# A six-layer network on eight cores: the last layer's first filters made two phases earlier, constants loaded a phase ahead, evictions in neighbouring runs, and the phases' openings reordered

## The chip, the cores and the metric

One Trainium2 chip; the program runs on 8 of its cores at once. The metric is device time in microseconds (us) of the slowest core, the median of several executions. A profiled execution of the same program gives the trace, which is that of the slowest core; it has a time of its own.

## What is computed

The input x is 32 images of 32x32 pixels with 64 channels, float32. In the reference, cut to what matters:

```
x = x + conv(gn(x))       # per image: softmax attention over 4 kernels, mixed 3x3 kernel, batch norm, relu
x = x + fourier(gn(x))    # 16 modes along height and width, 64x64 complex matrices, inverse, 64->256->64, layer norm
t = tokens(x)             # 32 sequences of 1024 tokens, 64 channels
t = t + gauss(ln(t))      # softmax over keys of exp(-|q - k|^2), values, per sequence
t = t + recurrence(ln(t)) # W.x, batch norm over ALL sequences, y_t = sigmoid(wx_t + V y_(t-1))
t = t + causal(ln(t))     # 4 heads, causal softmax attention
t = t + stu(ln(t))        # causal FFT convolution:
def _compute_spectral(u, sigma, phi, Mpp, Mpm):
    U_plus, U_minus = _stu_conv(phi, u, 4096)          # u with each of 16 filters phi
    s = sigma ** 0.25
    return einsum('btkd,k,kde->bte', U_plus, s, Mpp) + einsum('btkd,k,kde->bte', U_minus, s, Mpm)
```

Of four versions of the last layer's weights (for 1, 1/2, 1/4 and 1/8 of the sequence) a hard gate, an argmax over four logits, selects one. So the last layer is a causal convolution with 64x64 matrices of filters: for each frequency a 64x64 complex matrix, a sum of 16 (twice) weight matrices times the filters' spectra.

## The kernel before

Everything is written out by hand: each engine's program is a block of Python in which the order of the code is the order of the instructions, and semaphores, counted up by one engine and waited for by another, tie the engines together. A phase is one function with one block for all engines; it ends in a barrier, and no instruction of the next phase, a DMA neither, is issued before it. No scheduler moves anything. SyncE (SP) issues all DMAs, in the order of its program; "PEq", "SPq" in rows are an engine's sequencer. TensorE (PE) multiplies a weight tile that is loaded first (PEld) by moving columns; results stand in PSUM, eight banks of 512 values in 128 partitions, and an eviction is a copy from PSUM to SBUF by VectorE (DVE) or ScalarE (ACT). POOL (GpSimd) does powers, squares and fills.

The batch norm of the recurrence needs all 32 sequences, so every core does the first two phases for all 32 images, its own four first, and only from the recurrence on are there four sequences per core (`OWN` = 4). Times of the phases stand in the table below.

- `conv_fourier_phase`: 16 pairs of images, software-pipelined (`step(q, e)` for pair q in buffers e). Before the loop stands an opening for pairs 0 and 1 that lines up all engines: image statistics and `image_norm`, sums of the kernels' taps (`tap_sum`, L844), the softmax over kernels (`attention` on PE, `scores`, `mixture`, `exponentials`, `weights`), the mix of the four 3x3 kernels (`kernel`, L713, nine instructions for a pair), the convolution, relu (`relu`, L535), residual. `conv_w` (0.79 MB) is one of seven `first_loads`, which SP issues after the statistics' input and two images of pair 0. At the phase's end POOL and VectorE do the layer norm of the last two images in four steps each: times 1/std, times ln_g, plus ln_b, add (`norm_steps`, L275).
- `gauss_attention_phase`: 32 samples. Its constants are loaded at its start. PE does for each sample 32 score products and as many products of exponentials and values; ScalarE, which has two exponentials for each, keeps step with it. VectorE and PE fit in between: the norms of sample m + 2 (`begin`: sum over channels L1300 and centring L1301; `sum_squares`, `normalise` L1314), its projections (`project`, `project_keys`, `transposed`, `projected`, `keys`), the norms as rows for the scores (`norms`), output and division (`take_output`, `divide`, L1350) and the moments for the batch norm. Two more things run along: `set_weights` (the gate and sigma^0.25, samples 3 to 6) and `mix_filters` (L1419), which forms `w_mats`, for each partition (32 filters, real and imaginary) a 64x64 matrix of weights, as sixteen multiply-adds over 1024 values each, at the end of samples 8 to 23. Their input comes in four loads of 2 MB.
- `recurrence_phase`: the scan as sweeps to a fixed point, over `wx` (in the partitions two groups, 2 x 1024 values). In gaps between the sweeps PE computes `w_psi`, the spectra of the last layer's filters, eight 128x128 copies on VectorE (L1704), and `w_psi_top` for the highest frequency.
- `causal_attention_phase`: first constants, casts and fills; then for samples 0 and 1 the opening: transposes of y, layer norm, keys and queries split into three bf16 parts (the parts are written to DRAM and read back stacked, `bounce` and `stack`), and `row_scores`, 48 of them for sample 0 (four heads, up to 1024 keys), each followed by a maximum on VectorE (L2334); then a loop over the samples in a table's order.
- `convolution_phase`: frequencies in five groups of filters, `GROUPS = ((0, 1), (1, 1), (2, 2), (4, 2), (6, 2))` (first block of frequencies and number of blocks, out of eight). For a group PE makes the 64x64 matrices (`make`, L2534: weights `w_mats`, moving columns `w_psi`), DVE and ACT evict the made banks (`take_part`, L2597: 512 values, read as they stand in PSUM, written every 256 bytes), and PE multiplies (`multiply`, L2551) each frequency's matrix with the input's spectra, lags i = 0..7 with 8 - i blocks of 4 samples, so 4 x (8 - i) columns in one run. Between the makes of group 0 it transforms the four samples (`transform`, L2570, two halves each, `take_spectra` L2605 evicts each in three copies) and computes the highest frequency with 64 products of 8 columns (`g_top`, L2579). Two banks for each half are to be filled by the makes, one for each half is for the transforms.
- `synthesis_phase`: staging (L2722), inverse transform, output.

## Time and profile before

| | |
|---|---|
| median of 3 runs | 1870.27 us (1865.05 to 1871.9) |
| profiled execution, its own time | 1867.49 us |
| span of its slowest core, the traced one (core 4) | 1865.7 us (others from 1854.1) |
| PE, DVE, ACT, POOL busy | 1664.0 (89%), 1187.9 (64%), 1072.7 (57%), 550.7 (30%) |
| mean granted clock of PE, all cores | 0.938 to 0.944 |
| first phase | 0 to 653.5 us, first step at 56.4 |
| Gauss phase | 653.5 to 1341.3; between its first exponential at 684.8 and 1330.3 PE is busy 637.1 of 645.5 us |
| recurrence phase | 1341.3 to 1403.4 |
| causal phase | 1403.4 to 1675.6; row scores of sample 0 from 1446.9 |
| convolution phase | 1675.6 to 1844.5 |
| synthesis phase | 1844.5 to 1865.7 |

How to read it: the whole is a chain of six phases with a barrier between each two, so what is cut from one phase's length is cut from the span. Busy time is that of one core. The granted clock is the share of TensorE's full clock, 2.4 GHz; 0.50 is 1.2 GHz. The phases' edges are the first instructions of each in the timeline.

### The profile page before, as it was taken

To read this page: it belongs to the slowest core of one execution; us is meant where nothing else is said; L and a number is where in the kernel's file an instruction comes from. 1 tells how busy PE (TensorE), PEld (TensorE's weight loads), DVE (VectorE), ACT (ScalarE), POOL (GpSimd) and SP (SyncE) were. 2 spreads that over 40 slices of the span, in tenths; PEclk is the share of its full clock that TensorE was granted. 3 is DMA by queue.
4 is the path that set the end of the run, shared out by engine and by line. 5 is a ranking of instruction groups with operands and counts; after the bars stand their busy time and mean duration, and the time that the engine had idled before them with its cause. 6 is when DMAs were issued, how large, how long until landed. Compare 5 with 4: busy or idle time off the path is not lost. (4 is left out here: it accounts for less than half of the span.)

```text
span 1865.7 us, 44074 instructions; the slowest of 8 cores (1854.1 to 1865.7 us)
## 1 busy us (share of the span) xinstructions
PE 1664.0 (89%) x19114; PEld 945.0 (51%) x19114; DVE 1187.9 (64%) x2381; ACT 1072.7 (57%) x1422; POOL 550.7 (30%) x428
## 2 busy tenths in 40 slices
PE   2999999999999559999999999999593899979998
PEld 1666666667666323333333333333251245548896
DVE  4677777677776446777777777776313767425663
ACT  1455555555555328777877887887431056645663
POOL 0034433433443433444443443443203201010000
PEclk9999999999999869999999999999895589987999
DMA  6332342233220011200001110000004322000001
GB/s 175 86 73 67 69 106 63 67 87 89 61 67 19 23 31 37 93 33 12 18 12 57 34 40 13 18 12 6 4 1 81 63 53 53 2 1 3 4 5 29
DMA packets 77068, 82.39 MB, mean 44 GB/s; under 512 B 54716, under 2 KB 57532, under 8 KB 75836
## 3 DMA queue, kind: packets, MB, share of 16 engines
q1 hardware_dynamic: 76872, 79.54, 17.6%
q8 instruction: 152, 2.49, 0.6%
q14 instruction: 44, 0.36, 0.1%
HBM read 65.79 MB, written 13.73 MB: 43 GB/s over the span
## 5 line engine op out<-in xcount | busy, mean ns | idle before, releaser
L1267 ACT ACTIVATE b_e<-b_scores,b_k 128x1024 f32<-128x1024 f32 x256 | 270.7, 1107 | 165.1 <-PE b_scores L1191 163.8
L1191 PE MATMUL b_scores<-b_qa,b_ka 64*128 64x512 f32 x1024 | 256.0, 618 | 2.3 <-DVE b_k L1339 2.3
L1276 ACT ACTIVATE b_e<-b_e 128x2048 f32<-128x2048 f32 x128 | 244.7, 1911 | 10.4
L1198 PE MATMUL b_attn<-b_e,b_xn 128*64 128x512 f32 x1024 | 247.9, 605 | 1.5 <-ACT b_e L1276 1.5
L1056 POOL TENSOR_TENSOR b_st<-b_st,b_minus_half 128x8 f32<-128x8 f32 x64 | 105.0, 1641 | 179.7 <-DVE b_st L1307 179.7
L1198 PEld LDWEIGHTS b_attn<-b_e,b_xn 128*64 128x64 f32 x1024 | 62.1, 136 | 172.0 <-issue 141.5
L1191 PEld LDWEIGHTS b_scores<-b_qa,b_ka 64*128 64x128 f32 x1024 | 88.6, 187 | 110.1 <-issue 101.8
L2334 DVE TENSOR_REDUCE c_top<-c_rows 128x1 f32<-128x512 f32 (+3 forms) x192 | 102.1, 554 | 49.5 <-PE c_rows L2007 30.8
L2227 ACT ACTIVATE c_p<-c_keys 128x512 f32<-128x512 f32 (+3 forms) x192 | 89.9, 491 | 69.2 <-PE c_keys L2026 43.7
L2597 DVE COPY g_filt<-g_made 128x512 f32<-128x512 f32 x64 | 79.5, 1322 | 62.7 <-PE g_made L2534 62.5
L244 POOL TENSOR_TENSOR a_st<-a_st,a_minus_half 128x2 f32<-128x2 f32 x32 | 22.5, 703 | 323.3 <-DVE a_st L754 246.6
L2597 ACT COPY g_filt<-g_made 128x512 f32<-128x512 f32 x64 | 79.8, 1354 | 58.8 <-PE g_made L2534 58.2
L1060 POOL TENSOR_TENSOR b_qk<-b_qk 128x1024 f32<-128x1024 f32 x32 | 60.6, 1893 | 123.1 <-DVE b_qk L1327 123.1
L1051 POOL TENSOR_TENSOR b_sqr<-b_cen 128x512 f32<-128x512 f32 x64 | 66.5, 1039 | 93.7 <-DVE b_cen L1301 93.7
L304 PE MATMUL a_ps<-a_image,a_mixed_w 128*64 128x512 f32 x384 | 91.4, 609 | 1.2 <-DVE a_sm L687 1.2
L2004 PE MATMUL c_rows<-c_ks,c_qs 96*128 96x512 bf16 (+3 forms) x192 | 74.9, 395 | 12.5 <-DMA c_ks<-bounce_scratch 5.8
L2534 PE MATMUL g_made<-w_psi,w_mats 64*64 64x128 f32 (+1 forms) x2560 | 71.1, 263 | 14.4 <-PEq L85 7.9
L573 ACT COPY a_ft<-a_ps 64x512 f32<-64x512 f32 x64 | 37.0, 578 | 71.7 <-PE a_ps L382 71.0
L1314 DVE TENSOR_TENSOR b_xn<-b_cen,b_st 128x512 f32<-128x512 f32 (+1 forms) x64 | 66.9, 1045 | 17.5 <-POOL b_st L1056 17.5
L584 ACT ACTIVATE a_big<-a_ps,a_b 128x512 f32<-128x512 f32 x64 | 44.0, 687 | 53.8 <-PE a_ps L413 53.8
L251 POOL TENSOR_TENSOR a_ln<-a_ln,a_minus_half 128x8 f32<-128x8 f32 x30 | 49.3, 1644 | 77.1 <-DVE a_ln L812 77.1
L2534 PEld LDWEIGHTS g_made<-w_psi,w_mats 64*64 64x64 f32 x2560 | 62.5, 144 | 18.6 <-issue 12.8
(359 smaller groups left out, 3495.2 us busy)
## 6 DMA issues: line engine op xcount, KB each, us to landing
a_image<-xp_dram SPq DMA_DIRECT2D x64, 289.0 KB, 7.5
a_xs<-xc_dram SPq DMA_DIRECT2D x16, 512.0 KB, 6.6
a_xr<-x_dram SPq DMA_DIRECT2D x32, 256.0 KB, 9.2
x_scratch<-a_x SPq DMA_DIRECT2D x32, 256.0 KB, 3.0
b_x2in<-x_scratch SPq DMA_DIRECT2D x32, 256.0 KB, 2.7
b_m_in<-stu_m_dram SPq DMA_DIRECT2D x4, 2048.0 KB, 9.0
bounce_scratch<-c_parts SPq DMA_DIRECT2D x8, 384.0 KB, 4.2
c_qs<-bounce_scratch SPq DMA_DIRECT2D x24, 128.0 KB, 4.8
```

The costliest lines, as they stand in the source:

```text
L304: pe.matmul(ps1[yp * C:(yp + 1) * C, s, 0:512], mixed_w[:, e, s * COLUMNS + t * C:s * COLUMNS + (t + 1) * C], image[:, 2 * e + s, yp:yp + ...
L1056: pool.tensor_tensor(st[k][:, 2], st[k][:, 3], minus_half.ap(), ALU.pow).then_inc(S[f"rstd{k}"], 1)
L1191: t = pe.matmul(scores[:, kb % 2, h * HT:(h + 1) * HT], ka[rows, m % 2, kb * P:(kb + 1) * P], qa[rows, m % 2, :], start=True, stop=True)
L1198: t = pe.matmul(attn[h * C:(h + 1) * C, m % 2, :], xn[:, m % 3, token_block(kb), :], e2[:, kb % 4, h * HT:(h + 1) * HT], start=(kb == 0), ...
L1267: act.activation(e1[:, kb % 4], scores[:, kb % 2], ACT.Exp, bias=k2[:, m % 2, kb * 32:kb * 32 + 1]).then_inc(S["e1"], 1)
L1276: act.activation(e2[:, pair], e1[:, pair], ACT.Exp).then_inc(S["e2"], 2)
L1314: dve.tensor_tensor(out, cen[k][:, :, from_channel:C], per_tile(st[k][:, 2], C - from_channel), ALU.mult)\
L2004: t = pe.matmul(rows_ps[:, n % 2, 0:hi - lo], qs[0:R, slot, h, qb * P:(qb + 1) * P], ks[0:R, slot, h, lo:hi], start=True, stop=not diagonal)
L2227: act.activation(p[:, (g % 2) * H + h, 0:hi - lo], keys_ps[:, n % 2, 0:hi - lo], ACT.Exp).then_inc(S["e"], 1)
L2334: dve.tensor_reduce(top[:, lo // 512, h * KB + qb:h * KB + qb + 1], rows_ps[:, n % 2, 0:hi - lo], X, ALU.max, negate=True)\
L2534: t = pe.matmul(made_tile(g, n, par)[to:to + C, x], mats[rows, q * eq + x, :], psi[rows, par, :, first * FB // 2:first * FB // 2 + half], ...
L2597: copy(filters(g)[:, par, :, :, q * eq:(q + 1) * eq].rearrange("p i f x -> p x i f"), made_tile(g, n, par))\
```

## The change

The arithmetic is the same. What is done where is changed in every phase:

- First phase. The statistics' input, the six small constants and `conv_w` (with a semaphore of its own) are issued before the images. On VectorE the statistics' variance and norm come before the tap sums. On PE, ACT and DVE pair 1's attention and kernel mixes come after pair 0's convolution instead of before. At the end, `last_steps`: VectorE multiplies the last two images' centred values by ln_g and adds ln_b to the residual while POOL does the powers, which leaves two steps for POOL and two for VectorE.
- The Gauss phase's constants and its first two inputs are loaded in the first phase, in SP's program at pair 5, into tiles of a class `Gauss` that lives through both.
- Gauss phase. `begin` is split: the sum over channels comes before `divide`, the centring (`begin_centre`) after it; `set_weights` and `mix_filters` move from the end of a sample to between `keys` and `moments`; the filters' input comes in 16 loads of 0.5 MB.
- `wx`, `gram`, `phis`, `basis` and the causal phase's `p` share one tile, which makes room.
- Recurrence phase: loads the causal phase's constants and the first t3, casts them on VectorE, and fills its tiles on POOL.
- Causal phase: PE makes the filters of group 0 here, eight `make(q)` of 32 products, three in the opening of each of samples 0 and 1 and two behind; ScalarE evicts them (16 copies) in `take_part`. The 64 products for the highest frequency follow, two behind each of the first 32 row scores of sample 0; ScalarE copies them once.
- Convolution phase: begins with eight transforms, into four banks; then group 1 is made and group 0 multiplied. The spectra lie as `[P, NF, 2, OWN, NBLK]` instead of `[P, NF, 2, NBLK, OWN]`: a product's moving columns and its output are now four runs of 8 - i values. All evictions of made filters and spectra write neighbouring runs (4 or 8 values) and read PSUM with strides, where before they read in a row and wrote with strides.

The core of the diff, first SP in the first phase:

```diff
-            load(0, 0)
+            load_statistics(0, 0)
             for dst, src in first_loads:
                 sp.dma_start(dst.ap(), d[src]).then_inc(first_consts, 16)
+            sp.dma_start(conv_w.ap(), d["conv_w"]).then_inc(kernels_loaded, 16)
+            load(0, 0)
...
+                if q == 5:
+                    for dst, src in gauss.loads:
+                        sp.dma_start(dst.ap(), d[src]).then_inc(next_loaded, 16)
```

PE in the first phase:

```diff
-            group_means(1, 1)
             pe.wait_ge(S["sm_in"], 1)
-            attention(1, 1)
-            pe.wait_ge(S["sm_in"], 2)
-            pe.wait_ge(S["var1"], 2)
+            pe.wait_ge(S["var1"], 1)
             for s in range(2):
                 convolution(0, 0, s)
             last_row(0, 0)
+            group_means(1, 1)
...
             y_transposes(0, 0)
+            attention(1, 1)
+            pe.wait_ge(S["sm_in"], 2)
             x1_transposes(0, 0)
```

VectorE at the end of the first phase:

```diff
+            for s in range(2):
+                centred, home = last_steps(s)[0][0], last_steps(s)[1][0]
+                dve.tensor_tensor(centred, centred, ln_g.ap().unsqueeze(1).broadcast_to([P, NT, C]), ALU.mult).then_inc(last_scaled, 1)
+                dve.tensor_tensor(home, home, ln_b.ap().unsqueeze(1).broadcast_to([P, NT, C]), ALU.add).then_inc(last_scaled, 1)
```

VectorE in the loop of the Gauss phase:

```diff
                     divide(m - 1)
+                if start:
+                    begin_centre(m + 2)
                 if not last:
                     keys(m + 1)
+                if m < FIRST_PIECE:
+                    set_weights(m)
+                elif m < FIRST_PIECE + PIECES * SETS:
+                    mix_filters(m - FIRST_PIECE)
                 if m >= 2:
                     moments(m - 2)
...
-                if m < FIRST_PIECE:
-                    set_weights(m)
-                elif m < FIRST_PIECE + PIECES * SETS:
-                    mix_filters((m - FIRST_PIECE) // SETS, (m - FIRST_PIECE) % SETS)
```

PE in the causal phase:

```diff
+            def make(q):
+                if q >= 2:
+                    pe.wait_ge(S["made_taken"], 2 * (q - 1))
+                for x in range(8):
+                    for par in range(2):
+                        for part in range(2):
+                            rows, to = slice(part * C, (part + 1) * C), (part + par) % 2 * C
+                            t = pe.matmul(made_tile(q, par)[to:to + C, x], w.mats[rows, q * 8 + x, :],
+                                          w.psi[rows, par, :, 0:FB // 2], start=True, stop=True)
+                t.then_inc(S["made"], 1)
...
                     row_scores(-1, 0, r, h)
+                    n = r * H + h
+                    if n == 0:
+                        pe.wait_ge(S["made_taken"], 16)
+                    if n < C // 2:
+                        top_frequency(2 * n)
+                        top_frequency(2 * n + 1)
```

ScalarE in the causal phase:

```diff
+            def take_part(q):
+                act.wait_ge(S["made"], q + 1)
+                for par in range(2):
+                    act.copy(filters[:, par, :, :, q * 8:(q + 1) * 8],
+                             made_tile(q, par).rearrange("p x i f -> p i f x")).then_inc(S["made_taken"], 1)
...
             for m in range(2):
+                take_part(3 * m)
                 square(0, m)
+                take_part(3 * m + 1)
+                take_part(3 * m + 2)
```

PE in the convolution phase:

```diff
-                        t = pe.matmul(prod[h % 2][rows, at, 0:parts, i * OWN:], filters(g)[:, par, i, pair],
-                                      spec[:, f, 0:parts, 0:NBLK - i].rearrange("p a n b -> p a (n b)"),
+                        t = pe.matmul(prod[h % 2][rows, at, 0:parts, :, i:], filters(g, par)[:, i, pair],
+                                      spec[:, f, 0:parts, :, 0:NBLK - i],
...
-            for q in range(MADE[1]):
-                make(0, q)
-                transform(q // 2, q % 2)
-                if q == MADE[1] - 3:
-                    for e in range(C):
-                        t = pe.matmul(top[:, e, :], mats[0:C, e, :], psi_top.ap(), start=True, stop=True)
+            for b in range(OWN):
+                for h in range(2):
+                    transform(b, h)
```

The evictions of made filters in that phase:

```diff
-            copy(filters(g)[:, par, :, :, q * eq:(q + 1) * eq].rearrange("p i f x -> p x i f"), made_tile(g, n, par))\
+            copy(filters(g, par)[:, :, :, q * eq:(q + 1) * eq], made_tile(g, n, par).rearrange("p x i f -> p i f x"))\
```

**TensorE, opening of the causal phase.** `c_y_st` is the staged y, `c_cen` the centred input, `c_ks` and `c_qs` the stacks of keys and queries; `c_keys` and `c_attn` are PSUM banks that lie idle here. Before:

```order
L1968 MATMUL c_work<-c_ident,c_y_st 128x64 x8
L1980 MATMUL c_work<-c_ident,c_cen 64x128 x8
L1986 MATMUL c_work<-c_xt,c_w_qk 128x512 x2
L1992 MATMUL c_work<-c_w_v,c_xt 128x64 x8
L1968 MATMUL c_work<-c_ident,c_y_st 128x64 x8
L1980 MATMUL c_work<-c_ident,c_cen 64x128 x8
L1986 MATMUL c_work<-c_xt,c_w_qk 128x512 x2
L2004 MATMUL c_rows<-c_ks,c_qs 128x512
L2007 MATMUL c_rows<-c_maskb,c_identb 128x128
```
Now, from the same place:

```order
L2047 MATMUL c_work<-c_ident,c_y_st 128x64 x8
L2033 MATMUL c_keys<-w_psi,w_mats 64x64 x32
L2033 MATMUL c_attn<-w_psi,w_mats 64x64 x32
L2033 MATMUL c_keys<-w_psi,w_mats 64x64 x32
L2059 MATMUL c_work<-c_ident,c_cen 64x128 x8
L2065 MATMUL c_work<-c_xt,c_w_qk 128x512 x2
L2071 MATMUL c_work<-c_w_v,c_xt 128x64 x8
L2047 MATMUL c_work<-c_ident,c_y_st 128x64 x8
L2033 MATMUL c_attn<-w_psi,w_mats 64x64 x32
```
Further on, the last make and the first row score:

```order
L2033 MATMUL c_attn<-w_psi,w_mats 64x64 x32
L2083 MATMUL c_rows<-c_ks,c_qs 128x512
L2086 MATMUL c_rows<-c_maskb,c_identb 128x128
L2038 MATMUL c_keys<-w_psi_top,w_mats 64x8 x2
```
The makes stand between the transposes of y and those of the centred input, where PE would wait; the products for the highest frequency stand behind each row score.

**TensorE, opening of the convolution phase.** `w_u` and `n_u` are the same input, `w_psi_top` the spectra at the highest frequency. Before, from the middle of group 0's makes to the first product:

```order
L2534 MATMUL g_made<-w_psi,w_mats 64x64 x32
L2570 MATMUL g_prod<-w_dft,w_u 64x128 x8
L2579 MATMUL g_top<-w_psi_top,w_mats 64x8 x64
L2534 MATMUL g_made<-w_psi,w_mats 64x64 x32
L2570 MATMUL g_prod<-w_dft,w_u 64x128 x8
L2534 MATMUL g_made<-w_psi,w_mats 64x64 x32
L2570 MATMUL g_prod<-w_dft,w_u 64x128 x8
L2534 MATMUL g_made<-w_psi,w_mats 64x64 x64
L2551 MATMUL g_prod<-w_spec,g_filt 64x32
```
Now, from the phase's first instruction:

```order
L2664 MATMUL g_prod<-w_dft,n_u 64x128 x16
L2664 MATMUL g_made<-w_dft,n_u 64x128 x16
L2664 MATMUL g_prod<-w_dft,n_u 64x128 x16
L2664 MATMUL g_made<-w_dft,n_u 64x128 x16
L2633 MATMUL g_made<-w_psi,w_mats 64x64 x64
L2650 MATMUL g_prod<-w_spec,w_filt 64x32
```
The makes of group 0 and the products for the highest frequency are gone from here, and the transforms follow each other, in four banks.

**VectorE, one sample of the Gauss loop with mixing.** `b_ot` is the output taken from PSUM (`take_output`), `b_rec` and `b_om` are `divide`, `b_ka` the keys. Before:

```order
L1314 TENSOR_TENSOR b_xn<-b_cen,b_st 128x8x64
L1419 SCALAR_TENSOR_TENSOR w_mats<-b_m_in,b_ws,w_mats 128x1024
L1343 COPY b_ot<-b_attn 128x512
L1327 COPY b_qk<-b_work 128x1024
L1300 TENSOR_REDUCE b_st<-b_x2in 128x8
L1301 SCALAR_TENSOR_TENSOR b_cen<-b_st,b_x2in 128x512
L1349 RECIPROCAL b_rec<-b_work 128x8
L1350 TENSOR_TENSOR b_om<-b_work,b_rec 128x512
L1331 COPY b_ka<-b_work 128x1024
```
Now:

```order
L1383 COPY b_ot<-b_attn 128x512
L1367 COPY b_qk<-b_work 128x1024
L1333 TENSOR_REDUCE b_st<-n_x2in 128x8
L1389 RECIPROCAL b_rec<-b_work 128x8
L1390 TENSOR_TENSOR b_om<-b_work,b_rec 128x512
L1338 SCALAR_TENSOR_TENSOR b_cen<-b_st,n_x2in 128x512
L1371 COPY b_ka<-b_work 128x1024
L1463 SCALAR_TENSOR_TENSOR w_mats<-b_m_in,b_ws,w_mats 128x1024
L1401 TENSOR_TENSOR shared<-b_attn,shared 128x65
L1343 TENSOR_REDUCE b_st<-b_sqr 128x8
```
The multiply-add for `w_mats` stood ahead of `take_output` and now stands behind the keys; the centring (`b_cen`) has moved behind the division.

## Rows read from the trace of the kernel before

**Rows 1.** Timeline from 0: start us, us, engine line op out<-in xcount.

```profile
8.90 0.43 SPq L206 DMA_DIRECT2D a_conv_w<-conv_w_dram  x1
...
18.29 2.74 DVE L844 TENSOR_REDUCE a_tap_sum<-a_conv_w 64x256 f32<-64x1536 f32 x1 [11.80 <-DMA a_conv_w<-conv_w_dram]
...
29.14 3.80 DVE L713 SCALAR_TENSOR_TENSOR a_mixed_w<-a_conv_w,a_sm,a_mixed_w 128x192 f32<-128x192 f32 x9
...
50.71 1.45 ACT L535 ACTIVATE a_big<-a_ps,a_sm,a_bn_inv 128x512 f32<-128x512 f32 x2 [7.53 <-PE a_ps L314]
...
56.36 0.69 DVE L736 BATCH_NORM_STATS2 a_st<-a_ps 128x6 f32<-128x512 f32 x1
```

**Rows 2.** Timeline, end of the first phase, last pair's steps on POOL.

```profile
638.09 3.24 POOL L272 TENSOR_TENSOR a_ln<-a_ln,a_minus_half 128x8 f32<-128x8 f32 x2 [9.53 <-DVE a_ln L812]
...
646.37 1.59 POOL L275 TENSOR_TENSOR a_x<-a_x,a_ft 128x512 f32<-128x512 f32 x1
```

**Rows 3.** Timeline, opening of the Gauss phase.

```profile
653.47 0.10 POOL L1044 MEMSET b_minus_half<- 128x8 f32 x1 [5.50 <-POOLq L85]
...
662.29 0.69 PE L1102 MATMUL b_work<-b_wqk_t,b_rot_t 64*64 64x64 f32 x4 [26.36 <-DMA b_minus<-minus_dram]
...
669.64 0.68 DVE L1314 TENSOR_TENSOR b_xn<-b_cen,b_st 128x504 f32<-128x504 f32 x1 [1.76 <-POOL b_st L1056]
```

**Rows 4.** Timeline, VectorE, Gauss loop: two samples with mixing, two without.

```profile
959.87 0.69 DVE L1350 TENSOR_TENSOR b_om<-b_work,b_rec 128x512 f32<-128x512 f32 x1
...
980.07 0.69 DVE L1350 TENSOR_TENSOR b_om<-b_work,b_rec 128x512 f32<-128x512 f32 x1
...
1240.02 0.69 DVE L1350 TENSOR_TENSOR b_om<-b_work,b_rec 128x512 f32<-128x512 f32 x1
...
1259.69 0.69 DVE L1350 TENSOR_TENSOR b_om<-b_work,b_rec 128x512 f32<-128x512 f32 x1
```

**Rows 5.** Timeline, opening of the causal phase.

```profile
1403.36 0.11 POOL L1916 MEMSET c_minus_half<- 128x8 f32 x1 [55.27 <-POOLq L85]
...
1410.29 0.23 DVE L2270 CAST c_identb<-c_ident 128x128 bf16<-128x128 f32 x1 [8.99 <-DMA c_spread<-l_spread_dram]
```

**Rows 6.** Windows: stretch, us, busy of the five engines, PEclk, DMA share, GB/s.

```profile
1446.90:1466.90 20.00, 17.64 (x52) 3.96 (x52) 16.90 (x32) 0.00 (x0) 8.81 (x1) 0.50 0.79 129
...
1695.00:1705.00 10.00, 10.00 (x143) 10.00 (x142) 0.00 (x0) 0.02 (x1) 0.00 (x0) 0.50 0.01 2
...
1735.00:1765.00 30.00, 26.00 (x828) 23.31 (x820) 21.59 (x18) 22.24 (x19) 0.00 (x0) 1.00 0.02 4
```

**Rows 7.** Timeline, opening of the convolution phase.

```profile
1675.61 1.99 PE L2534 MATMUL g_made<-w_psi,w_mats 64*64 64x64 f32 x64 [7.89 <-PEq L85]
...
1680.45 1.09 PE L2570 MATMUL g_prod<-w_dft,w_u 128*64 128x128 f32 x16
...
1691.08 12.23 PE L2579 MATMUL g_top<-w_psi_top,w_mats 64*64 64x8 f32 x127
...
1712.31 2.86 PE L2534 MATMUL g_made<-w_psi,w_mats 64*64 64x64 f32 x128 [3.29 <-issue]
```

**Rows 8.** Copies by line: ns min/median/max, first and last start, forms.

```profile
L2605 DVE COPY w_spec<-g_prod x4: 1026/1038/1044, 1679.5 to 1707.0; 128x512 f32<-128x512 f32 x4
...
L2597 DVE COPY g_filt<-g_made x64: 1011/1334/1462, 1677.7 to 1826.6; 128x512 f32<-128x512 f32 x64
...
L546 ACT COPY a_xt<-a_ps x64: 578/579/581, 56.5 to 605.7; 64x512 f32<-64x512 f32 x64
...
L1704 DVE COPY w_psi<-r_spare x8: 272/272/274, 1359.5 to 1395.3; 128x128 f32<-128x128 f32 x8
...
L2722 ACT COPY i_staged<-w_spec x4: 1057/1060/1085, 1844.5 to 1847.4; 128x512 f32<-128x512 f32 x4
```

**Rows 9.** Products: timeline of 64 of them; one line's own durations.

```profile
1768.07 2.04 PE L2551 MATMUL g_prod<-w_spec,g_filt 128*64 128x64 f32 x64
...
L399 PE MATMUL a_ps<-a_inv_h,a_ft x1024: 219/222/222, 78.2 to 626.5; 128*64 128x64 f32 x171
```

More of the change, by code:

```diff
@@ L861, in _ @@
             image_norm(1, 1)
-            scores(1, 1)
-            mixture(1, 1)
-            for j in range(3):
-                kernel(1, 1, j)
-            residual(0, 0, 0)
             dve.wait_ge(consts, CONSTS)
```

415 lines of the change are left out of this document (236 added, 179 removed).

## The prediction

> **What bounds the kernel now.** I read the times first, then the windows by phase, then the timeline at each phase's edge, then the groups by line. The matrix engine is busy 89% of the span, and the big phases are full: between the first and the last scores of the Gauss attention it works 637.1 of 645.5 us, at full clock (the table above). Time can come only from places where it waits: four phase openings, one phase end, and short waits inside two loops. The chain of waits covers only the last 20 us, so each place is followed.
>
> **1. Opening of the first phase.** All seven first constants wait behind 2.2 MB of images: conv_w is issued at 8.90 us and VectorE begins the tap sums at 18.29 [rows 1]. The two tap sums end at 22.08, 3.8 us later, then come statistics and attention; the nine kernel mixes end at 32.94. The convolution ends at 50.7, when ScalarE's relu starts, and step 0 begins on VectorE at 56.36 [rows 1]. Now conv_w is issued ahead of the images, at about 5 us. The bytes ahead of it landed at some 200 GB/s, so its 0.79 MB lands near 10.8: estimate, from 9.5 to 13. The statistics come before the tap sums, which takes their 1.8 us off the path. Kernels ready: 10.8 + 3.8 + 9.0 (the 32.94 - 22.08 of before, less 1.8) = 23.6. The convolution starts 2.5 us ahead of that and needs 9.9, so it ends at 31.0 instead of 50.7. But the second pair's means, borders, attention and nine mixes, once done beside the wait, now follow it: means and variance 1.8, borders 1.9 (ScalarE does them ahead of relu), relu and residual 3.9, scores to the last mix 6.9, in all 14.6 us. Step 0 starts at 45.6: **-10.8**, taken as **-10.5** (-8 to -12). The constants for the mixings land near 33, ahead of their use at 34.
>
> **2. End of the first phase.** After the last variance POOL takes 3.24 us for two powers, then four steps of 1.6 us follow on POOL and, beside it, on VectorE, to 647.96 [rows 2]. Two of the four (times ln_g, plus ln_b) move into the time of the powers: 2 x 1.6 = **-3.1**. If VectorE cannot work beside POOL's power, nothing is won: 0 is the other end. The last store, its landing and the barrier stay.
>
> **3. Opening of the Gauss phase.** It starts at 653.47; the matrix engine waits for the last constant to 662.29, and the first normalisation is at 669.64, 16.2 us in [rows 3]. With constants and two inputs loaded a phase ahead, what is left is POOL's memsets (2.4), square (1.0), sum (0.9), then the copies of the turned weights (1.2), one product (0.7) and its eviction (0.3): 7.0 us. **-9.2** (-8.6 to -9.8). The loads themselves go on SP's queue in pair 5, where it waits for x1_ready anyway.
>
> **4. Gauss loop.** In 12 of the 16 mixing samples a sample takes 20.20 us (959.87 to 980.07), without mixing 19.67 (1240.02 to 1259.69) [rows 4]: the multiply-add that mixes the filters sits ahead of take_output, and projected, divide and the key projection are late. Moved between keys and moments, it delays norms, which has some 4 us before the next scores want its rows; divide comes earlier, since the centring moves behind it. 12 x 0.53 = 6.3, and about 2.2 for set_weights (samples 3 to 6), moved likewise: **-8.5** (0 to -10). The filters' loads in 16 pieces are two samples ahead.
>
> **5. Causal phase, opening.** The phase starts at 1403.36, the first useful VectorE operation follows the casts at 1410.29 [rows 5]. Constants, casts and fills now lie in the recurrence, where POOL (17 us of fills) and VectorE (0.7 us) are idle: **-7.3**. On ScalarE two evictions of made filters now stand ahead of the square that the chain needs, and four more ahead of take_xt. With copies of 0.6 us that delays it by about 1, with 1.3 us copies by 3.2; the makes may raise the clock for what follows, worth 1.2. **+0.5** (-1 to +3.2). The stack of sample 0 lands as long after as before.
>
> Then 32 of the 48 row scores get two top-frequency products each. Before, these 32 took 20.0 us, matrix engine busy 17.64, clock 0.50, the level of 1.2 GHz [rows 6]. The tops took 12.23 us for 127 records [rows 7], light in columns, and during them the clock was at the same level, 0.50 from 1695 to 1705 [rows 6]. I take it that it stays there: 12.2 us of added work less 2.4 us idle is +9.8 at most; records overlap (64 of a make in 1.99 us), so part fits under the scores' tails: **+6**. The low end is -1.5: at 2.4 GHz VectorE's maxima set the pace. So what is saved in the last phase is half paid here.
>
> **6. Convolution phase, opening.** From 1675.6 to 1712.3 the phase makes group 0, transforms four samples and computes the tops [rows 7]; 36.7 us. Left are eight transforms of 1.09 us, about 1.9 for the first three at the low clock, = 11.2, and the last sample's three evictions, 2: 12.5 us. **-24.** If the evictions stay at 1.04 us [rows 8], four samples of 3.2 us on ScalarE plus the two first transforms give 16.9: -19.8. **7. Products and makes.** Between 1735 and 1765 the matrix engine is busy 26.00 of 30 us [rows 6]: two banks per half wait for 1.3 us evictions. With faster ones **-3.5** (0 to -4).
>
> **What an eviction costs now.** Before, it reads in a row and writes every 256 bytes: 1.04 us [rows 8]. Now it writes runs of 4 or 8 values and reads PSUM with strides. Runs of 4 in the output cost ScalarE 0.58 us for 512 columns [rows 8], the full pace. A stride of 8 bytes in PSUM is free (128 columns in 0.27 us), a stride of 512 bytes in SBUF is not: 1.06 [rows 8]. No row has a large stride in PSUM, so 0.6 and 1.3 are the ends; I take 0.6 to 0.7, nearest to the one strided PSUM read there is. The Trainium skill (Advanced Engine Details and Errata, Memory Cachelines) has PSUM in lines of 8 bytes and wants every two consecutive elements together; by that rule the evictions stay dear and the time is that of the second rival.
>
> **Sum.** -10.5 -3.1 -9.2 -8.5 -7.3 +0.5 +6 -24 -3.5 = -59.6. Against the profiled execution's own 1867.5 that is 1807.9; the median of the runs is 2.8 above that execution, and I forecast **1810 us**. About 0.5% (9 us) is what a measurement of this kernel can tell from no change.
>
> **Rivals.**
> (a) *Strided reads of PSUM are dear.* +4.2 in the opening, +2.7 on ScalarE's causal chain, +3.5 in the loop: 1820. For: the 1.06 us row; against: the 0.27 us row.
> (b) *The clock rises among the row scores*, since makes run just ahead and tops fill the gaps: -6 - 1.5 = 1802. Against: in the last phase the tops went with a falling clock.
> (c) *The Gauss loop gains nothing*: the multiply-add, now in front of moments and norms, makes the matrix engine wait for the rows of the next scores instead of for om: 1818.
> (d) *Slower than before: the products slow down.* Their moving operand and output in PSUM were one run of 4 x (8 - i) columns, now four runs of 8 - i values; this touches 7 of every 8 of the 68 us of products (64 records, two pairs, in 2.04 us) [rows 9]. Each further multiple of their price is +59: at twice 1869, at three times 1929; it decides from about twice. Against: a product that writes runs of 4 lasts 222 ns [rows 9], and they are bound by weight loads, not by columns. The Trainium skill (PSUM — Partial Sum Buffer, Specifications) says that any non-contiguous pattern slows matmuls significantly; that is this rival.
>
> **Chances.** Forecast 0.43, (a) 0.22, (b) 0.14, (c) 0.15, (d) 0.04, and 0.02 that no case names. The range goes from 1796 (b with the good ends of terms 1 and 2) to 1834 (a and c together, and the bad end of term 1). Faster: all but (d) and the unnamed, 0.95; same 0.02 ((d) near twice); slower 0.03.
>
> **What the new profile shows.** Right: VectorE's first statistics of step 0 near 46 us; the Gauss phase's first normalisation 7 us after its first memset; om every 19.67 us from sample 8 on; the causal phase's first y staging at its first instruction; row scores of the first 32 in 26 us at clock 0.50; evictions of 0.6 to 0.7 us; the first product of the last phase 15 to 16 us after its first transform; 64 product records still in 2.04 us. Wrong: evictions of 1 us or more (a), clock 1.00 in the row scores (b), waits of the weight loads of the scores for b_k (c), product records above 61 ns apart at full clock (d).

## The result, and the profile after

The changed kernel takes **1811.16 us** in the median of 4 runs (1807.51 to 1879.18), the kernel before 1871.09 in the median of its 4; the ratio is 0.9679, 95% interval 0.9648 to 0.9710. That is faster, by 60 us (54 to 66 by the interval). The profiled execution took 1807.51 us, its spans go from 1800.3 to 1805.7 us (core 5, the traced one); before they went from 1854.1 to 1865.7.

All eight cores can be read in a trace, and each phase begins behind a barrier of its own core, so the gain can be cut into stages. The table has for each stage the median over the cores of (first or last start of one line) minus (that of the line ahead of it); "forecast" are the terms of the prediction.

| stage, to | before | after | change | forecast |
|---|---|---|---|---|
| step 0's statistics | 54.6 | 48.05 | -6.6 | -10.5 |
| last pair's power on POOL | 579.15 | 578.15 | -1.0 | 0 |
| Gauss phase's first memset | 15.35 | 12.40 | -2.95 | -3.1 |
| first exponential | 30.7 | 21.7 | -9.0 | -9.2 |
| first division | 26.95 | 26.9 | 0 | 0 |
| last division | 619.0 | 607.6 | **-11.4** | -8.5 (0 to -10) |
| first memset of the recurrence (ones) | 10.9 | 10.75 | -0.15 | 0 |
| causal phase's y staging | 69.2 | 62.05 | -7.15 | -7.3 |
| first row score | 36.0 | 35.85 | -0.15 | +0.5 |
| first causal exponential | 43.7 | 56.55 | **+12.85** | +6 (-1.5 to +9.8) |
| last causal exponential | 166.1 | 166.7 | +0.6 | 0 |
| first product of the last phase | 56.35 | 32.15 | -24.2 | -24 |
| last product | 126.5 | 123.1 | -3.4 | -3.5 |
| end | 22.2 | 21.5 | -0.7 | 0 |

The stages add up to -53.3 (medians need not add up to the span's); the median core's span fell by 55.0 (1859.85 to 1804.85). The slowest core, which the time is of, gained 60.0, since before it stood 5.8 us behind the median core and now 0.8. So the total of the forecast, 1810 us, is met, though three terms missed their own ranges: the opening of the first phase and the row scores on the costly side, the Gauss loop on the cheap one. In one of these four executions (1879.18 us) and in many later ones some cores show a lower clock for part of the time; stages are read on the others, and total times are compared only where an interval is given.

The same rows of the changed kernel, opening of the first phase, timeline (compare [rows 1]):

```profile
4.29 0.43 SPq L209 DMA_DIRECT2D a_conv_w<-conv_w_dram  x1
...
12.31 2.73 DVE L871 TENSOR_REDUCE a_tap_sum<-a_conv_w 64x256 f32<-64x1536 f32 x1 [2.35 <-DMA a_conv_w<-conv_w_dram]
...
21.32 3.80 DVE L736 SCALAR_TENSOR_TENSOR a_mixed_w<-a_conv_w,a_sm,a_mixed_w 128x192 f32<-128x192 f32 x9
...
22.89 7.92 PE L326 MATMUL a_ps<-a_image,a_mixed_w 128*64 128x512 f32 x24 [4.77 <-DVE a_mixed_w L736]
...
30.74 2.85 PE L336 MATMUL a_ps<-a_image,a_mixed_w 64*64 64x512 f32 x24
...
36.80 1.45 ACT L557 ACTIVATE a_big<-a_ps,a_sm,a_bn_inv 128x512 f32<-128x512 f32 x2
...
48.14 0.69 DVE L759 BATCH_NORM_STATS2 a_st<-a_ps 128x6 f32<-128x512 f32 x1
```

`conv_w` is issued 4.6 us earlier and the tap sums begin 6 us earlier than in the traced core of before. The nine mixes end at 25.1. The convolution of pair 0 now starts before they end (22.89), but pair 1's mixes, once done ahead of it, now come behind.

End of the first phase and opening of the Gauss phase, timeline ([rows 2, 3]):

```profile
626.32 3.40 POOL L291 TENSOR_TENSOR a_ln<-a_ln,a_minus_half 128x8 f32<-128x8 f32 x2 [8.02 <-DVE a_ln L835]
...
626.94 0.68 DVE L906 TENSOR_TENSOR a_ft<-a_ft,a_ln_g 128x512 f32<-128x512 f32 x1
627.54 0.68 DVE L907 TENSOR_TENSOR a_x<-a_x,a_ln_b 128x512 f32<-128x512 f32 x1
628.14 0.69 DVE L906 TENSOR_TENSOR a_ft<-a_ft,a_ln_g 128x512 f32<-128x512 f32 x1
628.75 0.68 DVE L907 TENSOR_TENSOR a_x<-a_x,a_ln_b 128x512 f32<-128x512 f32 x1
...
631.49 1.59 POOL L297 TENSOR_TENSOR a_x<-a_x,a_ft 128x512 f32<-128x512 f32 x1
...
638.68 0.10 POOL L1080 MEMSET b_minus_half<- 128x8 f32 x1 [5.60 <-POOLq L85]
...
645.13 0.68 DVE L1351 TENSOR_TENSOR b_xn<-b_cen,b_st 128x504 f32<-128x504 f32 x1
```

VectorE's two multiplications by ln_g and two additions of ln_b (L906, L907) run while POOL is still in its two powers, at 0.68 to 0.69 us each; POOL has two steps left instead of four. In the kernel before, VectorE's steps of the same kind stood beside POOL's own and took up to 1.63 us (core 4, timeline):

```profile
643.54 1.63 DVE L882 TENSOR_TENSOR a_ft<-a_ft,a_ln_b 128x512 f32<-128x512 f32 x1
```

The first normalisation comes 6.45 us after the phase's first memset, where it was 16.2.

The causal phase, timeline ([rows 5]), and the window from the first row score to the end of the 32nd with its products ([rows 6] has the same 32 scores before; columns as there):

```profile
1367.14 0.68 DVE L2403 TENSOR_SCALAR c_y_st<-states 64x1024 f32<-64x1024 f32 x1 [1.77 <-PEq L85]
...
1368.92 1.98 PE L2033 MATMUL c_keys<-w_psi,w_mats 64*64 64x64 f32 x64
...
1402.84 0.39 PE L2083 MATMUL c_rows<-c_ks,c_qs 96*128 96x512 bf16 x1 [2.90 <-DMA c_ks<-bounce_scratch]
...
1403.22 0.40 PE L2038 MATMUL c_keys<-w_psi_top,w_mats 64*64 64x8 f32 x4
```

```profile
1402.80:1435.60 32.80, 32.76 (x180) 19.69 (x180) 18.09 (x32) 0.00 (x0) 0.00 (x0) 0.51 0.47 81
```

The phase starts with y staging, as forecast, and the makes of the filters (L2033) stand where the matrix engine waited. But the 32 row scores with their products take 32.8 us instead of 20.0, and the matrix engine is busy 32.76 of them, at a granted clock of 0.51.

The convolution phase, timeline ([rows 7, 9]), and its evictions, by line ([rows 8]):

```profile
1648.21 3.68 PE L2664 MATMUL g_prod<-w_dft,n_u 128*64 128x128 f32 x32 [7.90 <-PEq L85]
...
1661.71 0.30 PE L2650 MATMUL g_prod<-w_spec,w_filt 128*64 128x32 f32 x2
...
1670.01 2.04 PE L2650 MATMUL g_prod<-w_spec,w_filt 128*64 128x64 f32 x64
```

```profile
L2687 ACT COPY g_filt<-g_made x56: 586/587/603, 1660.9 to 1766.8; 128x512 f32<-128x512 f32 x56
...
L2687 DVE COPY w_filt<-g_made x32: 691/692/693, 1683.6 to 1766.8; 128x512 f32<-128x512 f32 x32
...
L2696 ACT COPY w_spec<-g_prod x2: 587/587/587, 1651.9 to 1656.0; 128x512 f32<-128x512 f32 x2
```

From the first transform to the first product it is 13.5 us on this core; 64 products still take 2.04 us; and an eviction that reads PSUM with strides of 256 or 512 bytes and writes runs of 4 or 8 values takes ScalarE 0.587 and VectorE 0.692 us instead of 1.33.

### The profile page after: what moved, and what is told of

Read it like the earlier page. It is cut to its first block and busy times, and to the rows that moved or that the text cites. A ratio compares the mean times of both kernels' runs of the same rounds, so it can differ in the third digit from the quotient of the medians.

```text
span 1805.7 us, 44085 instructions; the slowest of 8 cores (1800.3 to 1805.7 us)
## 1 busy us (share of the span) xinstructions
PE 1658.0 (92%) x19114; PEld 951.8 (53%) x19114; DVE 1114.4 (62%) x2374; ACT 1029.4 (57%) x1431; POOL 548.7 (30%) x426
## 5 line engine op out<-in xcount | busy, mean ns | idle before, releaser
L1310 ACT ACTIVATE b_e<-b_e 128x2048 f32<-128x2048 f32 x128 | 244.6, 1911 | 10.9 <-issue 0.7
L2329 ACT ACTIVATE shared<-c_keys 128x512 f32<-128x512 f32 (+3 forms) x192 | 89.8, 491 | 72.2 <-PE c_keys L2105 44.3
L1096 POOL TENSOR_TENSOR b_qk<-b_qk 128x1024 f32<-128x1024 f32 x32 | 60.6, 1892 | 113.7 <-DVE b_qk L1367 113.7
L1995 POOL TENSOR_TENSOR c_st<-c_st,c_minus_half 128x8 f32<-128x8 f32 x8 | 13.1, 1638 | 249.5 <-DVE c_st L2397 249.5
L2102 PE MATMUL c_keys<-c_qs,c_ks 99*128 99x512 bf16 (+3 forms) x192 | 65.6, 351 | 8.5 <-DMA c_ks<-bounce_scratch 4.8
L815 DVE COPY a_ft<-a_ps 64x512 f32<-64x512 f32 x64 | 44.4, 694 | 41.1 <-PE a_ps L404 40.2
L2687 ACT COPY g_filt<-g_made 128x512 f32<-128x512 f32 x56 | 32.9, 588 | 63.5 <-PE g_made L2633 63.5
```

Source lines behind the costliest of these rows:

```text
L1310: act.activation(e2[:, pair], e1[:, pair], ACT.Exp).then_inc(S["e2"], 2)
L2102: t = pe.matmul(keys_ps[:, n % 2, 0:hi - lo], ks[0:R + 3, slot, h, kb * P:(kb + 1) * P], qs[0:R + 3, slot, h, lo:hi], start=True, stop=not ...
L2329: act.activation(p[:, (g % 2) * H + h, 0:hi - lo], keys_ps[:, n % 2, 0:hi - lo], ACT.Exp).then_inc(S["e"], 1)
```

## The experiments

Each kernel below is the changed one with the edit shown.

### 1. What do the products for the highest frequency cost?

Theory: two kinds of matmul in turn (bf16 scores, f32 products) hinder each other. Rival: at a clock of 0.50 the products simply take so long.

```diff
-                    if n < C // 2:
-                        top_frequency(2 * n)
-                        top_frequency(2 * n + 1)
+                    if n == C // 2 - 1:
+                        for e in range(C):
+                            top_frequency(e)
```

> The changed kernel, with the 64 products for the highest frequency in one run behind the 32nd row score instead of two behind each. From the first row score to the first exponential the kernel before takes 43.7 us (median of the cores), the changed one 56.55: the products cost 12.85 there, though 2.4 us of matrix-engine idle time was to be had. Theory 1: it is the alternation of bf16 scores and f32 products that costs, since weight loads of one kind do not hide behind the other; in one run their 128 records go at the pace of 143 in 10 us seen at clock 0.50, 9.0 us, and the stretch takes 43.7 + 9.0 = 52.7, 4 us less than now. Theory 2: the pace is set by the clock of 0.50 alone; then nothing overlaps here, what was hidden under the maxima comes on top, and the stretch takes 57 to 59. Time 1807 by the first, 1812 by the second, against 1811.

Measured: 56.9 us from the first row score to the first exponential, on all eight cores (56.9 to 57.2). The first theory's 52.7 is refuted; the second's 57 to 59 is met at its lower end. Timeline and window of the run of products, core 2:

```profile
1419.57 13.82 PE L2038 MATMUL c_keys<-w_psi_top,w_mats 64*64 64x8 f32 x128
```

```profile
1420.10:1433.30 13.20, 13.20 (x125) 13.20 (x124) 0.27 (x1) 0.00 (x0) 0.00 (x0) 0.50 0.01 1
```

128 records take 13.82 us at clock 0.50, 0.108 us each. In the kernel before, the row of 12.23 us for 127 records [rows 7] was a mixture: it began while the clock was still up, and only then fell, as the windows of that core (4) show, the first 2 us of the row and the next 2:

```profile
1691.00:1693.00 2.00, 2.00 (x36) 1.93 (x33) 1.96 (x3) 1.99 (x4) 0.00 (x0) 0.97 0.04 8
1693.00:1695.00 2.00, 2.00 (x21) 2.00 (x21) 0.67 (x1) 1.99 (x2) 0.00 (x0) 0.50 0.00 0
```

The pace that the first theory used, 143 records in 10 us, was too fast as well: the end of that window, 1695 to 1705, holds makes. So its number fell with its price, and its mechanism is a separate question. In turn with the scores the products add 12.8 us net although they also fill the 2.4 us in which the matrix engine was idle, so their gross price is some 15.2 instead of 13.8: alternating has a price of about 1.4 us, and what makes it no run isolated. The two nearly cancel: filled gaps against dearer products.

### 2. The same products where the matrix engine waits

```diff
-            return keys_ps[0:C, 0, :].rearrange("p (e i) -> p e i", e=C)
+            return rows_ps[0:C, 1, :].rearrange("p (e i) -> p e i", e=C)
...
                     make(q)
+                for e in range(24 * m, 24 * m + 16):
+                    top_frequency(e)
                 for i in range(2):
                     x_transposes(m, i)
...
                 if m == 0:
+                    for e in range(16, 24):
+                        top_frequency(e)
                     pe.wait_ge(S["rest"], 2)
...
+            for e in range(40, C):
+                top_frequency(e)
             pe.wait_ge(stacked, STACKS)
```

> The changed kernel, with the 64 products for the highest frequency moved out of the row scores into the places of the causal phase's opening where the matrix engine waits: 16 before the transposes of sample 0, 8 before its values, 16 before the transposes of sample 1, 24 behind the last make. Idle there: 2.3, 1.4, 2.5 and 2.9 us, 9.1 in all, against 9 to 12 us of products. Theory 1 (the row scores are bound by whatever is put between them): first row score to first exponential back at 43.7, opening longer by 1 to 3 us, time 1800 to 1803. Theory 2 (the opening's chain is as sensitive as the row scores, each product pushes the stack back): opening longer by 8 or more, time 1806 or more.

Measured: 43.6 us for the row scores (43.7 before the change) and 37.4 us of opening instead of 35.85, so -11.4 us by the stages. The first theory holds; the total time is compared with a control in experiment 7. TensorE's timeline of the opening, core 4:

```profile
1369.58 1.98 PE L2038 MATMUL c_rows<-w_psi_top,w_mats 64*64 64x8 f32 x32
...
1376.49 1.09 PE L2038 MATMUL c_rows<-w_psi_top,w_mats 64*64 64x8 f32 x16
...
1388.42 2.75 PE L2038 MATMUL c_rows<-w_psi_top,w_mats 64*64 64x8 f32 x32
...
1398.35 2.91 PE L2038 MATMUL c_rows<-w_psi_top,w_mats 64*64 64x8 f32 x48
...
1401.20 0.39 PE L2083 MATMUL c_rows<-c_ks,c_qs 96*128 96x512 bf16 x1
```

In three of the four places 32 records take 1.98 us, 16 take 1.09 and 48 take 2.91: 0.061 to 0.068 us each, in stretches at clock 1.00, a little over half of what they cost at 0.50. The third group, 32 records in 2.75 us, is slower, and the window of that stretch shows its granted clock at 0.69, between the two levels, so it had full clock for part of the time only:

```profile
1388.42:1391.17 2.75, 2.75 (x34) 2.73 (x35) 0.69 (x1) 1.07 (x2) 0.11 (x1) 0.69 1.14 140
```

The place decides twice: it is a gap, and in three of the four places the clock is at the higher of its two levels.

### 3. The order of the evictions

```diff
-            copy(filters(g, par)[:, :, :, q * eq:(q + 1) * eq], made_tile(g, n, par).rearrange("p x i f -> p i f x"))\
+            copy(filters(g, par)[:, :, :, q * eq:(q + 1) * eq].rearrange("p i f x -> p x i f"), made_tile(g, n, par))\
...
-            both, turned = (spec[:, :, a, b, blocks] for a in range(2))
-            source = spectra[b % 2][h].rearrange("p n f -> p f n")
+            both, turned = (spec[:, :, a, b, blocks].rearrange("p f n -> p n f") for a in range(2))
+            source = spectra[b % 2][h]
```

> The changed kernel, with the convolution phase's evictions of filters and spectra written as before: PSUM read in a row, SBUF written with strides. If the order of the eviction is what was gained there: evictions back at 1.0 to 1.35 us from 0.59 and 0.69, first transform to first product 17 us instead of 13.2, first to last product 126.5 instead of 123.1, in all +7, time 1818. Rival: the loop gained by the four runs of the spectra's layout or by another order of waits, and the evictions hide: 123 stays, time 1811 to 1815.

Measured: first transform to first product 19.95 us (13.2), first to last product 126.9 us (123.1), so +10.5 where +7 was expected, more of it in the opening. The evictions, by line, core 2:

```profile
L2687 ACT COPY g_filt<-g_made x56: 1301/1396/1541, 1660.0 to 1771.7; 128x512 f32<-128x512 f32 x56
...
L2687 DVE COPY w_filt<-g_made x32: 1298/1340/1446, 1684.7 to 1771.8; 128x512 f32<-128x512 f32 x32
```

The order of the eviction is the whole of what the product loop gained (126.5 before, 126.9 here, with the new layout of the spectra still in place; single cores lie between 125.9 and 129.0), and no gain of the layout itself shows there. Rival (a) of the prediction had put dear evictions at 4.2 + 3.5 us for these two stages; they cost 6.7 + 3.8.

### 4. The Gauss loop: two orders, one deadline

Mixing back at the end of a sample:

```diff
                     keys(m + 1)
-                if m < FIRST_PIECE:
-                    set_weights(m)
-                elif m < FIRST_PIECE + PIECES * SETS:
-                    mix_filters(m - FIRST_PIECE)
...
                     normalise(1, m - 1)
+                if m < FIRST_PIECE:
+                    set_weights(m)
+                elif m < FIRST_PIECE + PIECES * SETS:
+                    mix_filters(m - FIRST_PIECE)
```

> The changed kernel, with set_weights and the filters' multiply-add back at the end of a sample on VectorE. The loop from the first to the last division takes 619.0 us before and 607.6 now. If the place of the multiply-add is the whole gain: 619. If it is the 0.53 us of 12 of 16 samples and what set_weights costs in samples 3 to 6, with the 19.67 to 19.59 us of every sample from elsewhere: 617. If the order of division and centring carries it: 608 to 610. Time 1820 to 1822, or 1811 to 1813.

Measured: 610.1 us (607.6 in the changed kernel, 619.0 before), to 0.1 us the same on six cores. The place of the multiply-add, on which term 4 of the prediction rested, is worth 2.5 us by itself. Next the other order by itself:

```diff
-                if m:
-                    divide(m - 1)
                 if start:
                     begin_centre(m + 2)
+                if m:
+                    divide(m - 1)
```

> The changed kernel, with the centring of sample m + 2 ahead of the division of sample m - 1 on VectorE, as before; the multiply-add stays between keys and moments. First to last division: 619.0 us before, 607.6 now, 610.1 with only the multiply-add put back. Theory 1 (two delays ahead of one deadline, each alone hides): 609 to 610.5, the 19.67 instead of 19.59 us of every sample. Theory 2 (the division's place carries what the multiply-add does not): 616 to 617.

Measured: 609.4 us. That is worth 1.8 by itself. Both edits together:

> The changed kernel, with both put back: centring ahead of the division, multiply-add and set_weights at the sample's end; the filters' input still comes in 16 loads. If the two orders are the whole of the gain, 619.0 us from first to last division, with 20.2 us in 12 of 16 mixing samples; if the loads in pieces share in it, 612 to 617.

Measured: 619.1 us on every core, the 619.0 of the kernel before. So the orders are the whole gain and the loads in 16 pieces have no part in it; and it is an interaction: 2.5 and 1.8 alone, 11.5 together. From division to division, 12 of the 16 mixing samples take 20.2 us with both old orders, 19.64 with only the multiply-add put back, 19.68 with only the centring and 19.59 with neither. The VectorE and POOL rows show what stands in the way. Kernel with both old orders, core 2 (the kernel before has the same rows, at 994.58 to 1000.04):

```profile
988.56 1.28 DVE L1463 SCALAR_TENSOR_TENSOR w_mats<-b_m_in,b_ws,w_mats 128x1024 f32<-128x1024 f32 x1
...
991.64 1.89 POOL L1096 TENSOR_TENSOR b_qk<-b_qk 128x1024 f32<-128x1024 f32 x1 [3.73 <-DVE b_qk L1367]
...
992.19 1.89 DVE L1338 SCALAR_TENSOR_TENSOR b_cen<-b_st,n_x2in 128x512 f32<-128x512 f32 x1
...
994.24 0.69 DVE L1390 TENSOR_TENSOR b_om<-b_work,b_rec 128x512 f32<-128x512 f32 x1
```

and the changed kernel, core 5:

```profile
1005.68 1.89 POOL L1096 TENSOR_TENSOR b_qk<-b_qk 128x1024 f32<-128x1024 f32 x1 [3.22 <-DVE b_qk L1367]
...
1007.32 0.21 DVE L1389 RECIPROCAL b_rec<-b_work 128x8 f32<-128x8 f32 x1 [1.13 <-PE b_work L1193]
...
1007.57 0.69 DVE L1390 TENSOR_TENSOR b_om<-b_work,b_rec 128x512 f32<-128x512 f32 x1
...
1008.17 0.68 DVE L1338 SCALAR_TENSOR_TENSOR b_cen<-b_st,n_x2in 128x512 f32<-128x512 f32 x1
```

VectorE's centring, 0.68 us by itself, takes 1.89 when POOL's square of the projections (L1096, also 1.89) has just begun: it ends 0.55 us after POOL does. In the old order, division waits behind it, 1.28 us of multiply-add having gone ahead of all that. In the new one VectorE waits for the matrix engine anyway (1.13 us before the reciprocal) and centres when POOL is through. With only one of the two delays the slack in front of the division absorbs most of it; with both, it runs out: that is how the four periods read, the slack itself was not measured. The kernel with the old centring alone shows the long centring and no loss to speak of, core 3:

```profile
1007.82 1.90 POOL L1096 TENSOR_TENSOR b_qk<-b_qk 128x1024 f32<-128x1024 f32 x1 [3.21 <-DVE b_qk L1367]
...
1008.36 1.90 DVE L1338 SCALAR_TENSOR_TENSOR b_cen<-b_st,n_x2in 128x512 f32<-128x512 f32 x1
...
1013.47 1.28 DVE L1463 SCALAR_TENSOR_TENSOR w_mats<-b_m_in,b_ws,w_mats 128x1024 f32<-128x1024 f32 x1
```

The Trainium skill (SBUF — State Buffer, SBUF: two separate sides) says that VectorE with two operands in SBUF and a GpSimd operation that reads SBUF exclude each other for the whole instruction. The rows of this loop agree: the centring (two operands in SBUF) starts 0.55 us into POOL's square and ends 0.55 us behind it, and 240 of 256 centrings of sample m + 2 in the kernel before (eight cores) take 1.89 us, while the reciprocal, which reads PSUM, keeps its 0.21 us beside POOL. In the rows above the division begins as POOL ends; in the kernel with only the multiply-add put back it stands beside POOL for 0.47 of its 0.69 us and is no longer for it (core 3):

```profile
811.86 1.89 POOL L1096 TENSOR_TENSOR b_qk<-b_qk 128x1024 f32<-128x1024 f32 x1 [4.28 <-DVE b_qk L1367]
813.28 0.69 DVE L1390 TENSOR_TENSOR b_om<-b_work,b_rec 128x512 f32<-128x512 f32 x1
```

At the end of the first phase the same rule does not show: four VectorE instructions with two operands in SBUF (L906, L907) start inside POOL's two powers, which read SBUF too (8 values in each partition), and take 0.68 to 0.69 us all the same, on every core. The measurement decides: beside POOL's square of 1024 values VectorE stood still, beside its power of 8 values it did not. What tells the two apart no run shows.

### 5. The opening of the first phase: order of the work

Pair 1's attention and mixes ahead of pair 0's convolution again, on PE, ACT and DVE; the core of the edit:

```diff
             attention(0, 0)
+            pe.wait_ge(S["var1"], 1)
+            group_means(1, 1)
             pe.wait_ge(S["sm_in"], 1)
-            pe.wait_ge(S["var1"], 1)
+            attention(1, 1)
+            pe.wait_ge(S["sm_in"], 2)
+            pe.wait_ge(S["var1"], 2)
             for s in range(2):
                 convolution(0, 0, s)
```

> The changed kernel, with the old order of the first phase's opening on PE, ACT and DVE (pair 1's attention and kernel mixes before pair 0's convolution); loads in the new order. Step 0 begins at 48.05 us now, 54.6 before (medians of the cores). Theory 1: the second pair's work is in front of step 0 either way, the gain comes from the loads alone, and step 0 begins at 47 to 49. Theory 2: the reordering takes its 6.9 us off the path, and without it step 0 begins at 52 to 55.

Measured: 48.45 us (47.1 to 48.7), against 48.05. The first theory's range holds. Relu starts 6.3 us later (42.8 instead of 36.5), and step 0 follows it by 5.6 us instead of 11.6, so the reordering, the largest piece of the diff in this phase, is worth 0.4 us. That is too low a reading. In this execution the tap sums happened to begin at 11.2 us, not at 12.4 (medians of the cores): counted from there, it is 37.05 against 35.7, 1.35 us. And 48.05 is the latest reading of this opening: in the nine kernels of the experiments 1 to 4 and 7, whose first phase is unchanged, step 0 begins at 46.5 to 47.5 us, which puts the reordering at 0.9 to 1.9.

### 6. The opening of the first phase: order of the loads

```diff
-            sp.dma_start(conv_w.ap(), d["conv_w"]).then_inc(kernels_loaded, 16)
             load(0, 0)
+            sp.dma_start(conv_w.ap(), d["conv_w"]).then_inc(kernels_loaded, 16)
```

> The changed kernel, with conv_w issued behind the images of pair 0 instead of ahead. The tap sums begin at 12.3 us now and began at 18.3 before. Theory 1: conv_w is what everything waits for, and step 0 moves with it, by 4 to 6 us, to 52 to 54. Theory 2: the images, earlier now, give part of it back on ScalarE (borders), and step 0 begins at 49 to 51.

Measured: step 0 at 52.7 us, the tap sums from 17.35; the first theory's range. Of the 6.6 us that the opening gained, 4.65 are this one line (5.2 to 6.2 of 7.1 to 8.1 beside the nine other readings of the changed opening). Of the rest, experiment 5 gives the reordering 0.4 to 1.9; what the statistics ahead of the tap sums bring was not isolated, and of the kernel before there is one reading alone.

### 7. The better version, beside a control

The control is the changed kernel itself.

> The changed kernel itself, as the control for the two beside it: 1808 to 1812 us, first row score to first exponential 56.5 us.

> The version with the 64 products for the highest frequency in four gaps of the opening, timed again beside the control. By the stages of the first look it is 11.4 us shorter (43.6 instead of 56.5 us of row scores, opening 1.5 longer), so 1797 to 1801 us where the control has 1810.

And with the products in five places (14, 8, 6, 8 and 28 of them):

> The same with the products in five places: 14 before the transposes of sample 0, 8 before its values, 6 behind them, 8 before the transposes of sample 1, 28 behind the last make. If each product counts where its gap is full, the opening loses 1 us more than it gained, 36.5 instead of 37.4 us from staging y to the first row score, and the time is 1 us below the version in four gaps; if the second sample's stack sets the end, the places make no difference (37 to 38).

| | ratio to before | interval | first row score to first exponential | y staging to first row score |
|---|---|---|---|---|
| changed kernel | 0.9710 | 0.9654 to 0.9765 | 56.35 | 35.8 |
| products in four gaps | 0.9634 | 0.9605 to 0.9663 | 43.7 | 36.75 |
| products in five places | not recorded | not recorded | 43.9 | 36.3 |

The medians were 1829.11, 1811.66 and 1818.90 us, beside 1880.06 for the kernel before (1871.09 in the first comparison); the control missed its own 1808 to 1812, and the four gaps their 1797 to 1801. By the ratios the four gaps win 0.0076 of 1880 us, 14 us, though the two intervals still overlap a little (0.9654 to 0.9663); by the stages it is 12.65 - 0.95 = 11.7 us here and 11.4 in experiment 2. The gain among the row scores is the same on all cores; the opening's length differs by 2.5 us between cores, so its loss of 0.95 or 1.5 us is the less certain part. Between four and five places the stages differ by a quarter of a microsecond in the sum (80.45 and 80.2), which nothing here can tell apart, and so neither theory of the last expectation is settled. Nothing speaks against the version in four gaps, and its total time is the one that was compared with an interval.

## Why the prediction was right or wrong

The total is met, the working only in part, by its own steps:

- **1, opening of the first phase, -10.5: the direction right, the size (-6.6, or -7.1 to -8.1 by later readings) at or outside the end of its range of -8 to -12.** The step that failed is the size, in two places. On the traced core `conv_w` landed for the tap sums at 12.31 instead of near 10.8 (within the bounds given), the convolution took 10.7 instead of 9.9 us, and step 0 began at 48.14 instead of 45.6; the 14.6 us behind the convolution were right. And the 56.36 from which the gain was counted is that of one late core; the median core had 54.6. That the reordering would be repaid behind the convolution was said, and experiment 5 shows it: 0.4 to 1.9 us are left of 6.9.
- **2 and 3, the phase's end and the Gauss opening, -3.1 and -9.2: right,** at -2.95 and -9.0. The condition of term 2, that VectorE can work beside POOL's power, holds at full speed (L906, L907). Both are read from the stages; no run undid them.
- **4, Gauss loop, -8.5: the direction right, the size outside the range, and the mechanism only half.** The prediction named the multiply-add ahead of `take_output` and priced it by 12 x 0.53. It mentioned that the centring moves behind the division, but gave that no price and no part in the condition: the multiply-add put back alone costs 2.5 us, not 8.5. The runs showed an interaction of two delays: 1.28 us of multiply-add and 1.2 us in which the centring stands behind POOL. In sizes, the twelve mixing samples gave 7.3 us (20.20 to 19.59 each, not to the 19.67 forecast) where 6.3 was said, and samples 3 to 6 with `set_weights` gave 4.0 where 2.2 was said without a row. Rival (c), the loop gains nothing, is refuted.
- **5, causal opening, -7.3 + 0.5: right,** at -7.15 - 0.15. The two evictions ahead of the square and the four ahead of `take_xt` cost nothing net on the path to the stack; whether the clock gave back what they took was not separated.
- **5, row scores with products, +6: wrong, and beyond the bad end of +9.8.** The step that failed is the price, "12.23 us for 127 records", taken for a price at clock 0.50 though part of it ran at full clock, with the hope that "part fits under the scores' tails" subtracted from it. In a run at 0.50 they cost 13.8; in turn with scores the gaps were filled, but the products became dearer, so 12.8 were left, and the 32 scores took 32.8 us where 26 was forecast. The bound was no bound since it came from a row with a mixed clock. Rival (b), a rising clock, is refuted: the matrix engine was busy 99.9% of 32.8 us at a mean of 0.51.
- **6 and 7, last phase, -24 and -3.5: right,** at -24.2 and -3.4; evictions at the cheap end. In term 6 a slip of addition went the lucky way: 11.2 + 2 is 13.2 and not 12.5 us, and from the first transform to group 1's makes it was 11.2. The first product came 13.2 us after the first transform, where the list of signs had 15 to 16. Rival (a), dear strided reads of PSUM, is refuted by the row of 0.587 us: the rule of the Trainium skill (Advanced Engine Details and Errata, Memory Cachelines) that the prediction set beside it, two consecutive PSUM elements together, does not show in a copy of 512 values. Rival (d), slower products, is refuted by 2.04 us for 64 products.
- **Not foreseen:** -1.0 in the first phase's loop and -0.7 at the end, whose cause no run isolated, and that the slowest core came 5.0 us closer to the median one. The misses of 3.9, 6.9 and 0.6 us on one side and 2.9, 1.0 and 0.7 on the other, and those 5.0 us, nearly cancel (11.4 against 4.6 + 5.0) and left the sum within a microsecond or two; that nearness is luck.

## What to carry to other kernels

Work that is moved out of an empty place costs by where it lands: the same 64 products cost 13 us among scores at half clock and 1 to 1.6 us in gaps that were mostly at full clock, so look at the clock beside the gap, and take a price only from a row whose whole stretch had the clock of the new place. An order of instructions is worth little until the slack in front of the deadline is used up, and then far more (1.8 and 2.5 us alone, 11.5 together): undo such edits singly and together. And before reordering an opening, ask what comes after it: putting pair 1 behind the convolution moved the work and hardly shortened the sum, while one DMA issued 4.6 us earlier brought most of what was gained.

## What the hardware showed that was not expected

- A VectorE instruction with two operands in SBUF, 0.68 us by itself, took 1.89 us when it began 0.55 us into a POOL instruction of 1.89 us; beside the same POOL instruction a reciprocal that reads PSUM kept its 0.21 us and a division that reads PSUM its 0.69.
- Four VectorE instructions with two operands in SBUF, begun inside two POOL powers of 8 values in each partition, took 0.68 to 0.69 us each, so nothing held them; the second power took 1.80 us instead of 1.64.
- A matrix engine busy 32.76 of 32.80 us with bf16 scores and products of 8 columns had a mean granted clock of 0.51; a run of 128 such products alone, busy all the time, stayed at 0.50.
- A copy of 512 values from PSUM took 0.587 us on ScalarE and 0.692 us on VectorE when it read every 256 or 512 bytes and wrote runs of 4 or 8 values (a VectorE copy of 512 values that reads in a row, `b_ot`, takes 0.684); with the reading in a row and the writing every 256 bytes it took 1.3 to 1.4.
